# Transposes and mask products on half of the array's rows, in the attention loop of a six-layer transformer

**Profile.** The page is one execution under the profiler, slowest core; times in us unless marked ns, Lnnn a source line. Parts: engine busy times, 40 slices in busy tenths (PEclk is TensorE's granted clock), DMA queues, the critical chain, the costliest instruction groups (busy, mean ns, idle before and its releaser), DMA issues. The chain is left out here.

```text
span 3623.2 us, 163560 instructions
## 1 busy us (share of the span) xinstructions
PE 3346.1 (92%) x68276; PEld 2607.2 (72%) x68276; DVE 2664.5 (74%) x4444; ACT 2633.0 (73%) x4161; POOL 2968.6 (82%) x1763
## 2 busy tenths in 40 slices
PE   3760789999999999999999999999999999999994
PEld 1550467777777777777777777777777777777773
DVE  6565567777777777777777777777777777777775
ACT  3432367777777787777777787777777787777774
POOL 0321679999999999999999999999999999999991
PEclk8565899999999999999999999999999999999996
DMA  0004011111211111211111211111111111111111
GB/s 26 2 4 156 24 41 31 35 29 35 64 35 30 33 33 31 70 29 35 29 35 36 63 33 31 35 29 46 53 35 30 33 33 49 35 29 35 29 35 53
DMA packets 95860, 138.46 MB, mean 38 GB/s; under 512 B 31808, under 2 KB 40000, under 8 KB 94528
## 3 DMA queue, kind: packets, MB, share of 16 engines
q1 hardware_dynamic: 90096, 132.26, 14.4%
q10 hardware_dynamic: 5712, 5.49, 0.4%
HBM read 30.82 MB, written 4.19 MB: 10 GB/s over the span
## 5 line engine op out<-in xcount | busy, mean ns | idle before, releaser
L491 PE MATMUL R<-wqkv,xt 128*128 (+1 forms) x2304 | 1091.7, 597 | 13.0 <-POOL xt L781 6.6
L491 PEld LDWEIGHTS R<-wqkv,xt 128*128 128x128 f32 x2304 | 395.8, 192 | 296.8 <-issue 282.4
L795 POOL TENSOR_TENSOR rotated_k<-normed_k,scaled_tables 128x1024 f32<-128x1024 f32 x192 | 455.3, 2371 | 183.9 <-DVE normed_k L710 183.9
L792 POOL TENSOR_TENSOR rotated_q<-normed_q,scaled_tables 128x1024 f32<-128x1024 f32 x192 | 454.7, 2368 | 52.4 <-POOL scaled_tables L785 18.9
L799 POOL TENSOR_TENSOR rotated_q<-rotated_q,normed_q 128x1024 f32<-128x1024 f32 x192 | 453.5, 2362 | 15.1
L803 POOL TENSOR_TENSOR rotated_k<-rotated_k,normed_k 128x1024 f32<-128x1024 f32 x192 | 452.3, 2356 | 15.1
L801 POOL TENSOR_TENSOR normed_k<-normed_k,scaled_tables 128x1024 f32<-128x1024 f32 x192 | 454.7, 2368 | 0.0
L797 POOL TENSOR_TENSOR normed_q<-normed_q,scaled_tables 128x1024 f32<-128x1024 f32 x192 | 454.3, 2366 | 0.0
L538 PEld LDWEIGHTS b<-attn_out_t,wo 128*128 128x128 f32 x3072 | 372.9, 192 | 91.0 <-issue 91.0
L681 ACT ACTIVATE attn_out_t<-R 128x1024 f32<-128x1024 f32 x192 | 197.7, 1030 | 291.1 <-PE R L497 291.1
L538 PE MATMUL b<-attn_out_t,wo 128*128 128x128 f32 x3072 | 374.0, 275 | 0.4 <-issue 0.4
(11 more groups left out here) (271 smaller groups left out, 7445.3 us busy)
## 6 DMA issues: line engine op xcount, KB each, us to landing
values_ring<-values_raw SPq DMA_DIRECT2D x1536, 64.0 KB, 2.0
wqkv<-in_Wqkv SPq DMA_DIRECT2D x6, 1536.0 KB, 6.4
wo<-in_Wo SPq DMA_DIRECT2D x6, 512.0 KB, 4.0
keys_t<-in_zeros SPq DMA_DIRECT2D x5, 512.0 KB, 3.5
w<-in_W ACTq DMA_DIRECT2D x1, 2304.0 KB, 13.3
Y<-in_hidden SPq DMA_DIRECT2D x1, 2048.0 KB, 7.3
memory_res<-in_hidden SPq DMA_DIRECT2D x8, 256.0 KB, 2.9
x_mid<-Y SPq DMA_DIRECT2D x8, 256.0 KB, 2.0
```

What stands on the lines that cost most here:

```text
L491: mm = pe.matmul(region[:, 512 * h:512 * h + 512], x_tile[:, par, :], wf[:, bass.ds(o, 512)], start=True, stop=True)
L792: pool.tensor_tensor(Q4(rotated_q[:, :]), swapped(normed_q[:, :]), table(1), ALU.mult).then_inc(s["q_sin"], 1)
L795: pool.tensor_tensor(Q4(rotated_k[:, :]), swapped(normed_k[:, :]), table(3), ALU.mult).then_inc(s["k_sin"], 1)
```

**Starting point.**

| | before |
| --- | --- |
| time, median of 3 | 3624.46 us (3623.54 to 3626.12) |
| time of the profiled execution | 3625.06 us |
| its span | 3623.2 us |
| TensorE products busy | 3346.1 us (92%) |
| TensorE weight loads busy | 2607.2 us (72%) |
| GpSimd busy | 2968.6 us (82%) |
| VectorE busy | 2664.5 us (74%) |
| ScalarE busy | 2633.0 us (73%) |
| mean granted TensorE clock | 0.948 of full speed |
| queue 1: packets, MB | 90,096, 132.26 |

**Reference program.**

```
DIM, DEPTH, HEADS, DIM_HEAD, WINDOW = 128, 6, 16, 64, 32

def local_attention(q, k, v):              # own window of 32 keys and the one before
    bk2, bv2 = look(bk), look(bv)          # 64 keys for 32 queries
    mask = (it < jb) | (it > jb + w) | (jb == -1)
    sim = einsum('bhwie,bhwje->bhwij', bq, bk2) * 8.0
    sim = where(mask, -finfo.max, sim)
    attn = softmax(sim, -1)
    return einsum('bhwij,bhwje->bhwie', attn, bv2)

def attn_layer(x, Wqkv, qs, ksc, Wo):
    q, k, v = split(x @ Wqkv, 3)           # 16 heads of 64
    q, k = l2norm(q) * qs, l2norm(k) * ksc
    q, k = rotary(q), rotary(k)            # with position-dependent scales
    return local_attention(q, k, v) @ Wo

for i in range(DEPTH):
    x = attn_layer(shift_tokens(x), ...) + x
    x = ffn_layer(shift_tokens(x), ...) + x
```

**Modification.** Each of the loop's 128 x 128 transposes becomes two, one of partitions 0 to 63 and one of partitions 64 to 127. Each has 64 columns of output; the first halves go to the first PSUM bank of the region and the second halves to the second, and ScalarE's copy puts them back in the old order. The mask products no longer use a 128-row identity: `spreadb` holds in each half of the partitions a 32-row identity repeated for the 4 sequences, and zeros, so each of the two products has 64 rows, one on each half of the array. Their mask operand for odd turns is a fixed buffer, `mask_now`, which SyncE fills twice per layer with the pattern needed; it was picked from `maskb` by a computed offset. A semaphore increment stands ahead of each set of transposes and ahead of the mask products.

```diff
@@ tensors
-        identb = sb("identb", [P, P], BF16)
+        spreadb = sb("spreadb", [P, P], BF16)
+        mask_now = sb("mask_now", [P, PAIRS * 2 * WIN], BF16)
@@ preparation, VectorE
-            dve.tensor_copy(identb[:, :], ident[:, :])
+            for q in (slice(0, WIN), slice(64, 64 + WIN)):
+                dve.tensor_copy(spreadb[q, :].rearrange("p (b i) -> p b i", b=B), ident[q, q].unsqueeze(1).to_broadcast([WIN, B, WIN]))
+            for q in (slice(WIN, 64), slice(64 + WIN, P)):
+                dve.memset(spreadb[q, :], 0.0)
...
+            dve.tensor_copy(e["mask_now"][:, :].rearrange("p (c k) -> p c k", c=PAIRS),
+                            maskf[:, 0, :].unsqueeze(1).to_broadcast([P, PAIRS, 2 * WIN]))
@@ stream
-        flat = lambda t: t.rearrange("p c k -> p (c k)")
+        halves = lambda t: t.rearrange("p c (r k) -> p r c k", r=2)
+        banks = lambda t: t.rearrange("p (r c k) -> p r c k", r=2, c=PAIRS)
@@ stream, TensorE
             def transposes(region, src, sig):
+                pe.sem_inc(s["transposes_issued"], 1)
                 for p in range(PAIRS):
-                    mm = pe.transpose(region[:, p * P:(p + 1) * P], src[:, p * P:(p + 1) * P], ident[:, :])
+                    for r in range(2):
+                        t = slice(64 * r, 64 * r + 64)
+                        o = 512 * r + 64 * p
+                        mm = pe.transpose(region[:, o:o + 64], src[t, p * P:(p + 1) * P], ident[t, t])
                 mm.then_inc(s[sig], 1)
...
                     if par == 1:
                         pe.wait_ge(s["keys_cleared"], loaded(n - 1))
-                    m = (window(n - 1) + (NW - 1)) // NW if par == 1 else 2
+                        pe.wait_ge(s["mask_in"], layer(n - 1) * 32 + (window(n - 1) + (NW - 1)) // NW * 16 + 16)
+                    mask = mask_now[:, :] if par == 1 else maskb[:, 2 * HS:3 * HS]
+                    pe.sem_inc(s["mask_issued"], 1)
                     for a in range(2):
-                        pe.matmul(R0[:, a * HS:(a + 1) * HS], identb[:, :], maskb[:, bass.ds(m * HS, HS)],
-                                  start=True, stop=False, skip_group_check=True)
+                        q = slice(64 * a, 64 * a + 64)
+                        pe.matmul(R0[:, a * HS:(a + 1) * HS], spreadb[q, :], mask[q, :], start=True, stop=False, skip_group_check=True)
@@ stream, ScalarE (the same for keys_t, probs_t and attn_out_t)
-                    act.activation(flat(queries_t[:, :, :]), R0[:, :], ACT.Copy).then_inc(s["q_in_sbuf"], 1)
+                    act.activation(halves(queries_t[:, :, :]), banks(R0[:, :]), ACT.Copy).then_inc(s["q_in_sbuf"], 1)
@@ stream, SyncE (the first only where l > 0)
                     sp.dma_start(keys_t[:, 1, :, :].rearrange("p c k -> p (c k)"), e["zeros"]).then_inc(s["keys_cleared"], 16)
+                    sp.dma_start(mask_now[:, :], maskb[:, 0:HS]).then_inc(s["mask_in"], 16)
...
                 values(t0 + 1, 1)
+                sp.wait_ge(s["scores_made"], t0 + 1)
+                sp.dma_start(mask_now[:, :], maskb[:, HS:2 * HS]).then_inc(s["mask_in"], 16)
```

More of the change, by code:

```diff
@@ L98, in prep @@
 def prep(nc, e):
-    (XS, MS, w1, b1c, b2c, qks, ident, ones, identb, maskb, R0, R2, b6) = (e[k] for k in (
-        "XS", "MS", "w1", "b1c", "b2c", "qks", "ident", "ones", "identb", "maskb", "R0", "R2", "b6"))
+    (XS, MS, w1, b1c, b2c, qks, ident, ones, spreadb, maskb, R0, R2, b6) = (e[k] for k in (
+        "XS", "MS", "w1", "b1c", "b2c", "qks", "ident", "ones", "spreadb", "maskb", "R0", "R2", "b6"))
     DIM, DH, HALF, NW, HC, LAYERS, PAIRS, WIN, B = (e[k] for k in ("DIM", "DH", "HALF", "NW", "HC", "LAYERS", "PAIRS", "WIN", "B"))
@@ L380, in stream @@
 def stream(nc, e):
-    (XS, MS, tab, wqkv, wo, w1, w1_now, w2, b1c, b2c, qks, ident, center, ones, identb, maskb, R0, R2, R4, b6, b7) = (e[k] for k in (
-        "XS", "MS", "tab", "wqkv", "wo", "w1", "w1_now", "w2", "b1c", "b2c", "qks", "ident", "center", "ones", "identb", "maskb",
+    (XS, MS, tab, wqkv, wo, w1, w1_now, w2, b1c, b2c, qks, ident, center, ones, spreadb, mask_now, maskb, R0, R2, R4, b6, b7) = (e[k] for k in (
+        "XS", "MS", "tab", "wqkv", "wo", "w1", "w1_now", "w2", "b1c", "b2c", "qks", "ident", "center", "ones", "spreadb", "mask_now", "maskb",
         "R0", "R2", "R4", "b6", "b7"))
@@ L431, in stream @@
         norm_shift = sb("norm_shift", [P, 1])
-        names = ("buffers_cleared keys_cleared w1_in x_copied x_ready queries_made keys_made values_made "
+        names = ("buffers_cleared keys_cleared mask_in mask_issued w1_in x_copied x_ready queries_made keys_made values_made "
                  "q_squared k_squared q_summed k_summed q_sums_clamped k_sums_clamped q_logged k_logged "
@@ L437, in stream @@
                  "maxima_subtracted exps_made exp_sums sums_inverted probs_transposed probs_in_sbuf "
-                 "values_in_sbuf values_by_key attn_issued attn_made attn_normed attn_transposed attn_in_sbuf attn_projected "
+                 "values_in_sbuf values_by_key transposes_issued attn_issued attn_made attn_normed attn_transposed attn_in_sbuf attn_projected "
                  "mid_added mid_centred mid_squared variance_made variance_logged rstd_ready mid_normed "
@@ L641, in body @@
                     wait(act, "scores_made", n - 2, l)
-                    act.activation(flat(keys_t[:, 1 - par, :, :]), R0[:, :], ACT.Copy).then_inc(s["k_in_sbuf"], 1)
+                    act.activation(halves(keys_t[:, 1 - par, :, :]), banks(R0[:, :]), ACT.Copy).then_inc(s["k_in_sbuf"], 1)
                 if here(n, l):
@@ L647, in body @@
                     wait(act, "attn_made", n - 3, l)
-                    act.activation(flat(probs_t[:, :, :]), R4[:, :], ACT.Copy).then_inc(s["probs_in_sbuf"], 1)
+                    act.activation(halves(probs_t[:, :, :]), banks(R4[:, :]), ACT.Copy).then_inc(s["probs_in_sbuf"], 1)
                 if here(n - 4, l):
@@ L680, in body @@
                     wait(act, "attn_projected", n - 3, l)
-                    act.activation(flat(attn_out_t[:, :, :]), R2[:, :], ACT.Copy).then_inc(s["attn_in_sbuf"], 1)
+                    act.activation(halves(attn_out_t[:, :, :]), banks(R2[:, :]), ACT.Copy).then_inc(s["attn_in_sbuf"], 1)
             act.preload_act_table_set(LN_EXP)
@@ L697, in _ @@
             dve.sem_inc(s["w1_in"], 16)
+            dve.sem_inc(s["mask_in"], 16)
             b1f = b1c[:, :, :].rearrange("p l c -> p (l c)")
```

**Forecast.** TensorE, at 16.30 us per tile, would need about 15.0, so GpSimd and the key path would bind at 15.4 to 15.5. Saving 0.8 us over some 190 tiles is 150 us: 3475 us, range 3442 to 3570.

**After the run.**

| | before | after |
| --- | --- | --- |
| time, median | 3624.0 us (4 runs, 3618.88 to 3626.12) | 3542.3 us (4 runs, 3538.09 to 3543.33) |
| span of the profiled execution | 3623.2 us | 3536.2 us |
| TensorE products | 68,276 | 74,420 |
| mean granted TensorE clock | 0.948 | 0.948 |

The account below looks back on a forecast made before the run.

Parts of the forecast that it names:

- TensorE sets the pace before: In the loop before the change, TensorE is busy for all 16.30 us of a tile, GpSimd for 15.02.
- The halves overlap: In the four transpose sets per tile, overlapping halves cut a set from 0.87 to about 0.44 us, 1.7 us per tile.
- The rival that the weight loads of the halves run one after the other: Sets still take 0.87 us, shape changes add 0.6 us per tile: about 3738 us; chance of slower 0.12.
- A change of tile shape costs 0.1 us: On TensorE, going from 128-row to 64-row tiles and back costs about 0.1 us; six more changes per tile give back 0.6.
- The mask transfers cost nothing: In the loop, the transfers that bring in the mask come early and add 0 us.
- GpSimd sets the pace at 15.4 to 15.5 us: In the loop after the change, GpSimd's order binds, 15.34 us at best, meeting the key path at about 15.4 to 15.5.
- The sum for TensorE: TensorE's need per tile after the transpose and mask savings and the shape changes: about 15.0 us.

**Why the prediction was right in its direction and total, and too high for the gain.**

The kernel became faster, 3542.3 us after 3624.0. The prediction was 3475 us with a range of 3442 to 3570, so the time lies in the range, but 67 us above the likeliest value: the gain was 82 us where about 150 were forecast. The main cause of what was measured is that TensorE still sets the pace, and that going to 64-row tiles and back costs 0.33 us each time, so that three of the four split sets win 0.04 us each; what is left of the gain comes from the fourth set and the mask products.

**TensorE sets the pace before: right.** It was busy for all of a loop turn of 16.30 us, and one extra small 128-row product per turn lengthened the kernel by 43 us, so nothing hid it. It has kept the pace after the change too: it is busy for 1496.6 of 1500 us in the middle of the loop, and GpSimd still waits in each turn.

**The halves overlap: right, with a miss in size.** In the changed kernel's trace the two transposes of a pair start 3 ns apart, and pairs follow each other every 62 ns; the prediction had taken 0.44 us for a set, 55 ns for each of its eight pairs, and eight at 62 ns are 0.50, some 0.2 us more in the four sets of a turn. The first pair of a set takes another 0.05, which belongs to the price of the change of shape below. That the overlap is what pays was shown by doing the same transposes one half after the other: the kernel took 3743.5 us, 201 us more. The rival that the weight loads of the halves run one after the other, so that a set still takes 0.87 us and the kernel 3738 us, did not come about: a set takes 0.64 us to the next start, or 0.55 before the mask.

**A change of tile shape costs 0.1 us: this is the step that failed.** The prediction charged six more changes of tile shape in each turn with 0.6 us in all, from a single row of the mask. They cost 1.0 us, and the way into the fourth set, which the prediction left out, another 0.14. An extra product of 64 rows ahead of the output projection made the kernel take 3726.5 us, the same product with 128 rows 3663.7 us. The 62.8 us between them are 0.33 us for each trip to 64 rows and back, and in the trace they are 0.09 us ahead of the product, 0.19 behind it and 0.05 in the next group. No weight load of the new shape starts ahead of its group, neither going in nor coming back, while among products of one shape the first load ran 0.11 us ahead or, behind the long products of a projection, 0.43. Three of the four sets stand alone among 128-row products and pay this in full. With only those three split the kernel took 3599.0 us after 3621.0, 22 us for all three, although each set looks 0.23 us shorter in the timeline. The Trainium skill, page "TensorEngine Tiling (Array Packing)", section "Key Properties", states that a change of the tiling mode drains TensorE. The trace agrees in that no load of the new shape runs under the older products, and 0.33 us is the price of a round trip here; how the wait inside the engine comes about, no run shows.

**What gave the gain.** On TensorE a turn is a balance. Eight pairs save 0.37 us in each of four sets, 1.5 us, and the two mask products save 0.21. Three round trips take 1.0 back, and the way into the fourth set 0.14: 0.09 ahead of it and 0.05 in its first pair. That leaves some 0.56 us; the turn that has nothing else in its way is 0.55 us shorter, 15.75 after 16.30. 0.44 us of it come from the probabilities' set with the mask, since 64-row score products follow and there is no way back to pay for: with only these two parts split the kernel took 3589.8 us, 31 us less, and its better turn was 0.37 us shorter, although there the mask still had to wait 0.06 us for the key copy.

**The mask transfers cost nothing: wrong for every second turn, by 0.24 us.** The transfers themselves cost nothing that shows, but the count that TensorE waits for is computed in registers behind its wait for the transposed keys. In those turns the mask starts 0.52 us after ScalarE's key copy ends, in the others 0.27, and the turns take 15.99 and 15.75 us. With the two waits swapped, so that the arithmetic is done while the keys are still awaited, both turns take 15.75 us and the kernel 3519.6 us. That is 23 us of the missing gain. The computation is longer than before the change, two register instructions of 216 and 32 ns instead of one of 155 ns, and the transposes beside it, which had covered it, are shorter.

**GpSimd sets the pace at 15.4 to 15.5 us: not reached.** The sum for TensorE was 15.0 us; it needs 15.75, 0.2 of the difference from the slower pairs and 0.5 to 0.6 from the changes of shape. GpSimd still waits for the normalised keys in each turn, 0.49 to 0.73 us in the changed kernel and 0.50 with the waits swapped. Whether it would bind at 15.34 stays untested.

**Why the total still fell into the range:** the range reached up to 3570 us, which left room for TensorE to keep the pace. That is the width of the range and not the sum: nothing in the sum foresaw the price of the changes or the cost of the count, and the engine that it named as the next to bind did not bind.

**What to carry to other kernels.**

In this kernel, splitting full-array products into halves that run side by side paid where the group behind them already used 64 rows; a group that stood alone among 128-row products had to save more than 0.33 us to be worth the trip. Price a change of tile shape from the whole stretch, from the start of the group ahead of it to the start of the one after the next, because the cost falls into the neighbours' time. When several waits stand together on the critical path, put the ones whose counts have to be computed ahead of the one that ends last.

**What the runs showed of the hardware that was not expected.**

- A product of 64 rows costs 0.33 us per turn more than the same with 128 rows, when it stands among 128-row products.
- A whole transpose of 128 columns starts every 109 ns, a pair of half transposes of 64 columns every 62 ns. The extra 128-row product of two 64-column passes, which start 56 ns apart, cost 0.22 us per turn all the same.
- In the sets of transposes, loads of 64 rows by 128 columns are recorded with a median of 138 ns, those of 128 rows by 128 columns with 141 ns. The Trainium skill, page "TensorE: Matmul & The Clock Gate", section "LDWEIGHTS (loading the stationary operand)", states that a load's time goes by its columns and not its rows; the trace agrees for the rows, but loads of 128 by 128 for the output projection are recorded with 192 ns, so the columns are not all that counts.
- The two halves of the array can pass each other: a mask product of the lower half started at 1999.86, ahead of three transposes of the upper half from 1999.92 that stand before it in the program. The Trainium skill, page "TensorE: Matmul & The Clock Gate", section "The mechanism", states that products keep strict program order in start and end. The starts in this trace differ from that, and the measurement decides.
